# Token centring folded into the weights of a top-2 mixture, and its constants made in the scan pass before it

### What is the reference?

```python
def _L1_ffn_ref(x, router_w, router_b, expert_w, expert_b):
    router_probs = jax.nn.softmax(x @ router_w + router_b, axis=-1)
    top_p, top_i = jax.lax.top_k(router_probs, K)                 # K = 2 of E = 8
    top_p = top_p / jnp.sum(top_p, axis=-1, keepdims=True)
    expert_out = jnp.einsum('bnd,edc->bnec', x, expert_w) + expert_b
    gathered = jnp.take_along_axis(expert_out, top_i[..., None], axis=2)
    return jnp.einsum('bnk,bnkc->bnc', top_p, gathered)

def _ln_t(v, eps=1e-05):
    m = jnp.mean(v, axis=-1, keepdims=True)
    s = jnp.var(v, axis=-1, keepdims=True)
    return (v - m) / jnp.sqrt(s + eps)

x = x + _L1_conv_ref(_ln_c(x), ...)     # four scan passes
t = _to_tokens(x)
t = t + _L1_ffn_ref(_ln_t(t), L1_ffn_router_w, L1_ffn_router_b, L1_ffn_expert_w, L1_ffn_expert_b)
```

### Which lines change?

The centred tokens are no longer formed. `Cm` is multiplied into the expert weights and the router weights once; `tiles` turns the raw sum with `Cm` in place of the identity, which gives turned and centred tokens; the copies to `nd` read the raw sum in `g.X`. The constants are made by VectorE and GpSimd between lines of the last scan pass, TensorE's fold stands between two groups of its lines, and the first four x2 loads are issued at that pass's start.

```diff
@@ scan_pass (i == 3 is the last pass)
+            if i == 3:
+                @block.sync
+                def _(sp):
+                    for n in range(4):
+                        load_x2(sp, g, n)
...
+                if i == 3:
+                    rows(first, first + 2)
+                    first += 2
+                    fold_centre(pe, g, folded)
                 rows(first, LINES // RING)
...
+                    if i == 3 and n >= 8:
+                        prepare_mixture(dve, g, n - 8, folded)
+
+            if i == 3:
+                @block.gpsimd
+                def _(pool):
+                    blank_mixture(pool, g)
...
+def blank_mixture(pool, g):
+    pool.memset(g.zero[:], 0.0)
+    for e in range(E1):
+        pool.memset(g.rev[:, e:e + 1], float(E1 - e))
+    pool.memset(g.sel[:].bitcast(F32), 0.0)
+    pool.memset(g.bias[:].bitcast(F32), 0.0).then_inc(g.mix_blank, 1)
+
+def fold_centre(pe, g, out):
+    pe.wait_ge(g.mix_loaded, 16 * MIX_LOADS)
+    pe.matmul(out[:, 0:E1 // 2 * C], g.Cm[:], g.wexp[:].rearrange("p e c -> p (e c)"), start=True, stop=True)
+    pe.matmul(out[:, E1 // 2 * C:E1 // 2 * C + G2], g.Cm[:], g.rt[:], start=True, stop=True).then_inc(g.mix_folded, 1)
+
+def prepare_mixture(dve, g, n, folded):
+    flat = g.bb[:].rearrange("p h c -> p (h c)")
+    if n == 0:
+        dve.wait_ge(g.mix_loaded, 16 * MIX_LOADS)
+        dve.tensor_tensor(g.unit[:], g.Cm[:], g.J[:], ALU.add).then_inc(g.mix_chain, 1)
+    elif n == 1:
+        dve.tensor_copy(g.rx[:, 0:P], g.Cm[:])
...
+    elif n == BLOCKS + 1:
+        dve.wait_ge(g.mix_blank, 1)
+        dve.wait_ge(g.mix_chain, BLOCKS)
+        dve.tensor_copy(g.sel[0:2 * G2], bcast(g.r16[0:2 * G2], 2, C))
...
+    elif n == BLOCKS + 7:
+        dve.wait_ge(g.mix_folded, 1)
+        dve.tensor_copy(g.wexp[:].rearrange("p e c -> p (e c)"), folded[:, 0:E1 // 2 * C])
+    elif n == BLOCKS + 8:
+        dve.tensor_copy(g.rx[:, P:TW], folded[:, E1 // 2 * C:E1 // 2 * C + G2])
@@ top2_mixture, DMA queue
                 def copy_tokens(t, i):
                     n = 2 * t + i
-                    wait(sp, s["xcs"], n + 1)
+                    wait(sp, s["x3"], n + 1)
                     wait(sp, s["z"], (n - 3) * EP)
                     for h in range(2):
                         for half in range(2):
-                            sp.dma_start(nd[t % 2][i][half * C:half * C + C, h, :],
-                                         nS[t % 2][i][h * C:h * C + C]).then_inc(nd_in[t % 2][i], 16)
+                            sp.dma_start(nd[t % 2][i][half * C:half * C + C, h, :].rearrange("p (v n) -> p v n", v=2),
+                                         xview(t, i)[h * C:h * C + C]).then_inc(nd_in[t % 2][i], 16)
@@ TensorE
-                pe.wait_ge(prep_done, 1)
-                def centre(t, i):
-                    n = 2 * t + i
-                    wait(pe, s["xparts"], n + 1)
-                    wait(pe, s["readA"], n)
-                    pe.matmul(bankA[:], Cmr[:], xh[:], start=True, stop=False)
-                    pe.matmul(bankA[:], Cmr[:], xl[:], start=False, stop=True).then_inc(s["centred"], 1)
                 def tiles(t, i):
                     n = 2 * t + i
-                    wait(pe, s["xcs"], n + 1)
+                    wait(pe, s["x3"], n + 1)
                     for bank, t0, done, free in order:
+                        wait(pe, s[free], n)
                         if bank is bankB:
-                            wait(pe, s["readB"], n)
                             wait(pe, s["gcopied"], n - 4)
                         for v in range(2):
-                            at = (t0 + v) * P
-                            last = pe.matmul(bank[:, v * TW:v * TW + TW], nS[t % 2][i][:, at:at + P], rx[:],
+                            last = pe.matmul(bank[:, v * TW:v * TW + TW], xview(t, i)[:, t0 // 2, v * P:v * P + P], rx[:],
                                              start=True, stop=True)
@@ turn_gates: unit, the identity, in place of rx[:, 0:P], which now holds Cm
-                                            rx[:, 0:P])
+                                            unit[:])
@@ ScalarE
-                def high_part(t, i):
-                    wait(act, s["x3"], n + 1)
-                    wait(act, s["centred"], n)
-                    act.activation(xh[:].rearrange("p (v n) -> p v n", v=2), xview(t, i), ACT.Copy
-                                   ).then_inc(s["xhigh"], 1)
-                def copy_centred(t, i):
-                    wait(act, s["centred"], n + 1)
-                    wait(act, s["tiledB"], n - 3)
-                    wait(act, nd_in[t % 2][i], (t // 2) * ND_SEM)
-                    act.activation(nS[t % 2][i][:], bankA[:], ACT.Copy).then_inc(s["xcs"], 1)
@@ GpSimd
-                def low_part(t, i):
-                    wait(pool, s["xhigh"], 2 * t + i + 1)
-                    pool.tensor_tensor(xl[:]..., xview(t, i), xh[:]..., ALU.subtract).then_inc(s["xparts"], 1)
-                pool.wait_ge(prep_done, 1)
@@ VectorE: the block of operations that made the constants at the start of the mixture goes away
-                dve.wait_ge(g.mix_loaded, 16 * MIX_LOADS)
-                dve.tensor_copy(rx[:, P:TW], g.rt[:])
...
-                dve.memset(m1[:], 0.0).then_inc(prep_done, 1)
-                dve.wait_ge(prep_done, 1)
```

More of the change, by code:

```diff
@@ L136 @@
 MIX_LOADS = 2 + 12 + 1 + 2
+G2 = 2 * E1
+BLOCKS = 6
+ROWS = BLOCKS * G2
+TILES = N // P
+TW = P + G2
 def load_mixture(sp, g, a):
@@ L1160, in scan_pass @@
         unit = m.sb("unit", [C, C])
+        folded = m.ps("fold") if i == 3 else None
         def line(j, slot):
@@ L1289, in _, with mixture_constants @@
                         store(n)
-def top2_mixture(nc, g, a, y_out):
[L1300 to L1304, removed]
+def mixture_constants(m, g):
+    g.rx, g.unit, g.rev = m.sb("rx", [P, TW]), m.sb("unit", [P, P]), m.sb("rev", [P, E1])
+    g.bb, g.bhi, g.bias = m.sb("bb", [ROWS, 2, C]), m.sb("bhi", [ROWS, 2 * C], F32R), m.sb("bias", [ROWS, 2 * C], F32R)
+    g.r16, g.hmask = m.sb("r16", [ROWS, G2]), m.sb("hmask", [ROWS, 2])
+    g.sel, g.zero = m.sb("sel", [ROWS, G2, C], F32R), m.sb("zero", [P, 1])
+    g.x2 = [[m.sb(f"x2_{u}{i}", [P, N]) for i in range(2)] for u in range(2)]
+    g.x2_in = [[m.sem(f"x2i{u}{i}") for i in range(2)] for u in range(2)]
+    g.mix_blank, g.mix_folded, g.mix_chain = (m.sem(n) for n in ("mix_blank", "mix_folded", "mix_chain"))
@@ new lines, in prepare_mixture @@
+def prepare_mixture(dve, g, n, folded):
[5 more added lines that the diff above has]
+        dve.tensor_copy(g.rx[:, 0:P], g.Cm[:])
+    elif n == 2:
+        dve.wait_ge(g.mix_chain, 1)
+        dve.tensor_tensor(g.r16[:], g.unit[0:ROWS, 0:G2], g.unit[0:ROWS, G2:2 * G2], ALU.add).then_inc(g.mix_chain, 1)
+    elif n < 3 + BLOCKS - 2:
+        q = n - 1
+        dve.wait_ge(g.mix_chain, q)
+        dve.tensor_tensor(g.r16[:], g.r16[:], g.unit[0:ROWS, q * G2:(q + 1) * G2], ALU.add).then_inc(g.mix_chain, 1)
+    elif n == BLOCKS + 1:
+        dve.wait_ge(g.mix_blank, 1)
+        dve.wait_ge(g.mix_chain, BLOCKS)
+        dve.tensor_copy(g.sel[0:2 * G2], bcast(g.r16[0:2 * G2], 2, C))
+    elif n == BLOCKS + 2:
+        dve.tensor_reduce(g.hmask[:], g.r16[:].rearrange("p (h e) -> p h e", h=2), AXX, ALU.add
+                          ).then_inc(g.mix_chain, 1)
+    elif n == BLOCKS + 3:
+        dve.wait_ge(g.mix_chain, BLOCKS + 1)
+        dve.tensor_tensor(g.bb[:], bcast(g.bn[:], 1, 2), bcast(g.hmask[:], 2, C), ALU.mult).then_inc(g.mix_chain, 1)
+    elif n == BLOCKS + 4:
+        dve.wait_ge(g.mix_chain, BLOCKS + 2)
+        dve.tensor_copy(g.bhi[:], flat).then_inc(g.mix_chain, 1)
+    elif n == BLOCKS + 5:
+        dve.wait_ge(g.mix_chain, BLOCKS + 3)
+        dve.tensor_copy(g.bias[2 * G2:4 * G2], g.bhi[2 * G2:4 * G2].bitcast(F32))
+    elif n == BLOCKS + 6:
+        dve.tensor_tensor(g.bias[4 * G2:ROWS], flat[4 * G2:ROWS], g.bhi[4 * G2:ROWS].bitcast(F32), ALU.subtract)
+    elif n == BLOCKS + 7:
[3 more added lines that the diff above has]
+        dve.tensor_copy(g.rx[:, P:TW], folded[:, E1 // 2 * C:E1 // 2 * C + G2])
@@ L1305, in top2_mixture, with load_x2 @@
+def load_x2(sp, g, n):
+    t, i = divmod(n, 2)
+    sp.dma_start(g.x2[t % 2][i][:], g.x2s[n:n + 1].rearrange("t p n -> p (t n)")).then_inc(g.x2_in[t % 2][i], 16)
+def top2_mixture(nc, g, a, y_out):
     GR = 2 * TILES * 2
@@ L1313, in top2_mixture @@
         m = Mem(nc, ctx, "tm")
[L1314 to L1321, removed]
+        rx, unit, rev, zero, sel, bias, wexp, rbias = g.rx, g.unit, g.rev, g.zero, g.sel, g.bias, g.wexp, g.rbias
+        x2, x2_in = g.x2, g.x2_in
         yo = [m.sb(f"yo{i}", [P, N]) for i in range(2)]
-        nS = [[m.sb(f"nS{u}{i}", [P, N]) for i in range(2)] for u in range(2)]
         nd = [[m.sb(f"nd{u}{i}", [P, 2, N]) for i in range(2)] for u in range(2)]
         Z = [m.sb(f"Z{i}", [P, 2, N]) for i in range(4)]
-        xh, xl, Cmr = m.sb("xh", [P, N], F32R), m.sb("xl", [P, N], F32R), m.sb("Cmr", [P, P], F32R)
```

(48 more changed lines are left out.)

### What does the profiler show before the change?

How to read it: one execution, slowest core, us unless ns; L and a number is a source line. 1 busy time by engine, 2 the same in 40 slices (tenths; PEclk the granted TensorE clock), 3 DMA queues, 4 the chain that set the end, 5 groups by cost and what they waited for, 6 DMA issues and landing times. The chain is left out here.

```text
span 2213.0 us, 40957 instructions
## 1 busy us (share of the span) xinstructions
PE 2096.7 (95%) x14474; PEld 1611.6 (73%) x14474; DVE 1273.2 (58%) x2621; ACT 1037.5 (47%) x2879; POOL 590.6 (27%) x644
## 2 busy tenths in 40 slices
PE   6999991799999989999999999999996999999999
PEld 3555550477777789999999999999994555555554
DVE  4777778566666633222222222222226999999998
ACT  4666664344444313333444444444445455454451
POOL 4555534222222200000000000000006655656561
PEclk9999995699999999999999999999996999999999
DMA  4955540222223200000000000000004555555543
GB/s 114 240 166 163 167 142 22 91 86 93 90 96 96 68 12 0 0 0 0 4 0 0 0 0 0 0 0 0 0 0 118 129 131 131 132 131 130 128 117 77
DMA packets 176417, 159.06 MB, mean 72 GB/s; under 512 B 25976, under 2 KB 126360, under 8 KB 176280
## 3 DMA queue, kind: packets, MB, share of 16 engines
q1 hardware_dynamic: 174584, 156.91, 26.1%
q0 software_dynamic: 512, 0.53, 0.1%
q10 hardware_dynamic: 1184, 0.00, 0.0%
HBM read 56.72 MB, written 67.11 MB: 56 GB/s over the span
## 5 line engine op out<-in xcount | busy, mean ns | idle before, releaser
L1194 PE MATMUL s_ps<-g_ring,g_T 128*128 128x128 f32 x7620 | 855.4, 274 | 7.6 <-DVE g_ring L1237 7.6
L1194 PEld LDWEIGHTS s_ps<-g_ring,g_T 128*128 128x128 f32 x7620 | 854.5, 191 | 8.3 <-DVE g_ring L1237 8.1
L1226 DVE SCALAR_TENSOR_TENSOR g_ring<-s_ps,s_xs 128x128 f32<-128x128 f32 x508 | 148.3, 292 | 421.3 <-PE s_ps L1194 421.3
L1574 POOL TENSOR_TENSOR g_X<-tm_x,g_X 128x512 f32<-128x512 f32 x64 | 83.4, 1325 | 869.0 <-DVE tm_m L1654 869.0
L1282 ACT ACTIVATE g_X<-g_ring 128x256 f32<-128x256 f32 x254 | 172.2, 678 | 294.2 <-DVE g_ring L1226 294.2
L1663 DVE TENSOR_TENSOR tm_Z<-tm_pg,tm_nd 128x1024 f32<-128x1024 f32 x256 | 299.0, 1209 | 10.1 <-PE tm_pg L1457 10.0
L1469 PE MATMUL tm_po<-tm_Z,g_wexp 128*64 128x512 f32 x1024 | 247.7, 605 | 0.0
L1266 ACT ACTIVATE g_X<-g_ring 64x256 f32 x256 | 106.8, 417 | 205.6 <-DVE g_ring L1226 203.3
L1226 DVE SCALAR_TENSOR_TENSOR g_ring<-s_ps,g_X 128x128 f32<-128x128 f32 x254 | 74.0, 292 | 211.0 <-PE s_ps L1194 211.0
L1277 ACT ACTIVATE s_xs<-g_X 128x256 f32<-128x256 f32 x254 | 161.4, 637 | 0.6 <-PEq L1176 0.6
L1457 PE MATMUL tm_pg<-tm_gT,tm_sel 96*128 96x512 f32 x512 | 146.9, 408 | 1.1 <-DVE tm_Z L1663 1.0
(11 more groups left out here) (279 smaller groups left out, 3140.4 us busy)
## 6 DMA issues: line engine op xcount, KB each, us to landing
tm_nd<-tm_nS SPq DMA_DIRECT2D x256, 128.0 KB, 2.4
g_X<-in_x SPq DMA_DIRECT2D x128, 128.0 KB, 3.0
x1s<-g_X SPq DMA_DIRECT2D x64, 256.0 KB, 2.1
x1tok<-g_X SPq DMA_DIRECT2D x64, 256.0 KB, 2.5
tm_x<-x2s SPq DMA_DIRECT2D x64, 256.0 KB, 2.9
y<-tm_yo SPq DMA_DIRECT2D x128, 128.0 KB, 2.5
g_X<-x1s SPq DMA_DIRECT2D x32, 256.0 KB, 2.8
x2s<-g_X SPq DMA_DIRECT2D x32, 256.0 KB, 2.0
```

The lines of the kernel that those rows point to most:

```text
L1194: last = pe.matmul(out, g.T[i][:, d * P:d * P + P], g.ring[(u - 1) % RING][:, images(c), d:d + 64], start=(d == 0), stop=(d == ND - 1))
L1226: dve.scalar_tensor_tensor(g.ring[n % RING][:, images(c), inner], conv, 0.0, x[:, images(c)], ALU.max, ALU.add).then_inc(y_ready[c], 1)
L1574: pool.tensor_tensor(xv, natural(x2[t % 2][i][:]), xv, ALU.add).then_inc(s["x3"], 1)
```

### How fast was the old version?

| what | value |
|---|---|
| time, median of 3 runs | 2211.32 us (2211.24 to 2211.95) |
| the profiled execution: time, span | 2214.93 us, 2213.0 us |
| busy: TensorE, VectorE, ScalarE, GpSimd | 95%, 58%, 47%, 27% of the span |
| last scan line's VectorE operation ends | 1658.55 us |
| first VectorE operation of the mixture starts | 1659.55 us |
| VectorE idle before each of its operations in the last scan lines | 0.82 us |
| TensorE's granted clock from 1660 to 1690 us, from 1700 to 2213 us | 0.50 to 0.52, 1.00 |
| x addition on GpSimd (`x3`), mean of 64 | 1325 ns |
| the selection's `A*rev` (L1712): mean of the steady steps, in the changeover | 1210 ns, 0.29 us |

### What was expected?

TensorE was taken to pace the mixture, VectorE being the next limit. The terms 2211.3 - 20 (steps) - 9 - 4 (changeover) + 1 (last scan pass) gave 2179 us; forecast 2178 us, between 2167 and 2192 us.

### Faster or slower?

The kernel now needs 1.8% less time.

| | before | after |
|---|---|---|
| time, median | 2211.28 us (4 runs) | 2173.24 us (4 runs, 2172.91 to 2173.81) |
| ratio after to before, 95% interval | | 0.9823 (0.9811 to 0.9836) |
| the profiled execution: time, span | 2214.93 us, 2213.0 us | 2173.03 us, 2171.2 us |
| busy: TensorE, VectorE, ScalarE, GpSimd | 95%, 58%, 47%, 27% | 95%, 57%, 45%, 24% |

What follows compares the result with a forecast made beforehand.

Steps and rivals of the forecast that it cites:

- TensorE's queue: Mixture, steady steps: TensorE's gapless batches pace 16.20 us per step; the centring multiplications hold 0.94 us, without them 15.26 us.
- I take 15.5 us per step: Mixture, 29 full steps: 0.7 us less per step despite VectorE work crowding the first half; minus 20 us.
- The changeover: Between last scan pass and mixture: earlier first tiles minus 9 us, second chunk minus 4 us.
- the earlier first tiles: Changeover: with constants and x2 at hand, first tiles start near 1660.9 instead of 1670.09; minus 9 us.
- The second chunk: Changeover, before the first selection: saves most of the same 4 us of splitting, centring and copying; minus 4 us.
- The last scan pass: New VectorE operations fit its 0.82 us idle between lines; fold and broken loop cost TensorE about 1 us.
- The token copies: Reads in 1 KB instead of 2 KB runs, at a DMA share of 0.55, should stay hidden.
- The way to a slower kernel: Mixture: TensorE's clock falls to half for stretches; seven of 29 steps doubled add about 105 us; slower 0.03.

### Why was the prediction right?

It was right in its mechanism and its range: 2178 us were forecast, 2173.24 us measured (2211.28 before). Three terms of its sum were off in size, two of them too cautious and one too small a cost. That it came within 5 us is in part luck: the two gains were set 9.2 us too small by the traces, and the overlooked 2.1 us of the last scan pass took some of that back.

- **The main cause is TensorE's queue, 26.5 us by the traces.** The prediction said that TensorE's batches in the mixture follow each other without a gap and that the two centring multiplications held it for 0.47 us per chunk. The step of two chunks fell from 16.20 to 15.28 us, and the stretch with full steps, from the first `Z` product to the last `y` addition, from 510.33 to 483.79 us. With TensorE's two multiplications put back alone, as spare work, the stretch took 510.73 us and the kernel 2198.15 us, 24.9 of the 38.0 us given back, while VectorE was busy only 90.3% and waited. With ScalarE's and GpSimd's part put back and TensorE's left out the step stayed at 15.28 us (kernel 2177.46 us).
- **The mis-sized term of the step: "I take 15.5 us per step".** The prediction worked out that TensorE would allow 15.26 us and VectorE needed 14.7 on average, and then added a quarter of a microsecond because VectorE's work crowds one half of the step. Both averages were met (15.28 and 14.6 us), the surcharge was not. VectorE's halves are still unequal: `Z` pairs that open a half start at 1854.14, 1862.18 and 1869.42, so 8.04 and 7.24 us apart, while TensorE's tile batches keep 7.64 us. As these starts read, the shorter half makes up for the longer one. The term was -20 us by forecast and -26.5 us by the traces.
- **The changeover**, from the last scan line to the first `Z` product. Forecast was -13 us, of which 9 by the earlier first tiles and 4 by the second chunk; measured -15.7 us. The first tiles came 8.8 us earlier in the trace (1670.09 to 1661.31), as forecast. The second chunk's came 11.2 us earlier and the third's 13.4 us (1679.24 to 1665.83), since the first three chunks now follow each other by 2.0 to 2.5 us where they had needed 4.4 us and more through splitting, centring and copying. With the constants and first loads put back into the mixture the changeover took 29.94 us, against 24.38 with them early and 40.07 before: 5.6 us belong to the early constants and loads. The other 10.1 us, by difference, go with the centring. Putting back its ScalarE and GpSimd work without the old chain of waits cost 3.9 us there, and putting back TensorE's part left the changeover at 24.22 us. The 6.2 us that remain would be the old chain of waits from ScalarE over GpSimd and TensorE back to ScalarE; no run shows this by itself.
- **The last scan pass.** The forecast of +1 us counted the fold of `Cm` into the weights and the loop of lines that is broken in two for it. The fold cost 0.65 us, and VectorE's new operations cost nothing: each ended within the 0.82 us that VectorE idles between lines, the longest at 0.67 us. With all of them but without the early memsets the pass took 284.99 us, as it did with only two of them in it. But the pass became 3.1 us longer, and the prediction missed 2.5 us of it because it left GpSimd's memsets of the constants out of the sum. Their 0.95 us memset at the pass's start ran beside VectorE's first two copies, which took 1.36 instead of 0.59 us, and TensorE, waiting for them, began its first lines at a lower clock. With the memsets a few lines later the copies took 0.59 us and the pass 2.5 us less; the kernel's time moved from 2173.24 to 2172.49 us, which the spread of runs does not separate.
- **The token copies** in runs of 1 KB stayed hidden, as forecast: 2.4 us from issue to landing and a DMA share of 0.55 in the steady steps, before and after.
- **The way to a slower kernel**, a TensorE that loses its clock in the steady steps, did not come: the granted clock stays at 1.00 from 1750 to 2050 us, and the queue is still without gaps there. In the changeover the clock does move (0.50 from 1664 to 1672 us in the changed kernel), but little hung on it: with TensorE's two multiplications put back it was 1.00 up to 1676 us, and the changeover took 24.22 instead of 24.38 us. The first steps with `Z` products are another matter: in the run with the memsets later TensorE was granted 0.50 in place of 1.00 from 1684 to 1688 us, and the stretch behind the first `Z` was 3.0 us longer.

The Trainium skill, "Perfetto Trace Analysis", section "Identifying the Most-Contended Engine", says to judge TensorE's headroom by MFU (the share of the peak arithmetic that the kernel does) and by the share of time with weight loads, rather than by matmul busy time. By the weight loads alone (53% of the steady windows before, 52% after) TensorE would seem half free; no figure here gives the MFU. The measurement decides otherwise here: 0.94 us of added multiplications per step lengthened the step by 0.93 us.

### What carries over to other kernels?

Where batches of the pacing engine start back to back, work out what an operation holds of it from the starts of its neighbours (0.24 us here), not from its mean duration (0.40 us), and give that term its full weight. Then ask whether the next engine's average fits below the new pace; here it did (14.6 of 15.28 us), and unequal halves of its work cost nothing. Before work moves into the slack of a tight alternation between two engines, look at what a third engine's share of it does to their first operations: the new work in the gaps was free here, and the memsets beside the first copies cost 2.5 us of the pass, more than the fold, though the kernel's time does not separate that from its spread.

### What did the runs show of the hardware that was not expected?

- A GpSimd memset that reads nothing held up a VectorE copy: two copies took 0.59 us without it (before, and with the memsets later) and 1.36 us with it. The Trainium skill, "SBUF — State Buffer", section "SBUF: two separate sides", has VectorE in a two-port mode and any GpSimd operation exclude each other for whole instructions; the trace agrees, in that the later copy ends 0.15 us after the memset of 0.95 us does (1372.61 and 1372.46 us).
- The same selection operation `A*rev` took 1242 ns on average beside GpSimd's low part in the steady steps before, and 291 ns in the run that had that low part at another moment. Products that read PSUM (`Z`, 1209 ns before and 1207 to 1210 ns in the runs) did not change in any of them.
- A TensorE that had paused at the start of a scan pass (2.64 us in the changed kernel) got a mean granted clock of 0.68 over the first 4 us there, with the first line 3.88 us after the first copy; with TensorE's multiplications put back into the mixture it was the same (2.65 us, 0.68, 3.89 us). In the run with ScalarE's and GpSimd's work put back the copies were held at least as long (1.50 us) and TensorE paused at least as long (2.79 us), but the clock stayed at 1.00, and the first line came after 2.91 us. The whole pass took 284.99 us with the memsets later, 286.08 us with the memsets early and the clock at 1.00, and 287.47 us with the memsets early and the lower clock. So of its 2.5 us about 1.1 go with the held copies and 1.4 with the clock, and the second part is not there in every execution.
